# A fused graph layer and Mamba block: graph read, norm and projections two slots sooner and spread, softplus of the second pair later, the last pair's correction beside the silu

### What does this kernel compute?

```python
x = x + (adj @ (layernorm(x) @ W) + bias)                       # graph layer
h = layernorm(x) @ W_fc1.T + b_fc1                              # 256 -> 512
u, z = split(h @ W_in.T)                                        # 1024 channels each
u = silu(causal_conv4(u) + conv_b)
dt, B, C = split(u @ W_xproj.T, [32, 48])
delta = softplus(dt @ W_dt.T + b_dt)
# for each step t and channel d, with 16 states:
#   h = exp(delta*A) * h + (delta*u) * B ;  y = sum(h * C)
y = (y + u * D) * silu(z)
x = x + (y @ W_out.T) @ W_fc2.T + b_fc2
```

### What does the change do?

Only slot numbers change. The graph products of a chunk end, and its read, mean, variance, reciprocal root and normalisation run, two slots sooner. The projections u, the convolutions c and the projections z begin one or two slots sooner, with wider gaps. The dt products of the last two pairs are one slot sooner. The second pair's softplus (g = 1) is two slots later in all three steps. The last pair (g = 3) keeps its ScalarE step in slot 24, but its correction moves from slot 27 to 38 and its GpSimd step from 29 to 40; the silu is issued in slot 37, as before. `AT_SKIP` of the last output pair moves from 7 to 6. `gnn_schedule` is computed from these numbers, so the graph products are shared out anew.

```diff
-AT_SKIP = (39, 40, 4, 7)
+AT_SKIP = (39, 40, 4, 6)
 AT_OUT = (7, 8, 9, 10)
 AT_STORE = 12
-AT_GEND = 7
-AT_GREAD = 10
-AT_G = 12
-AT_MEAN = 11
-AT_VAR = 14
-AT_RSTD = 15
-AT_XN = 17
+AT_GEND = 5
+AT_GREAD = 8
+AT_G = 10
+AT_MEAN = 9
+AT_VAR = 12
+AT_RSTD = 13
+AT_XN = 15
 AT_HOLD = 14
-AT_U = (19, 20, 23, 26)
-AT_C = (22, 25, 28, 31)
-AT_Z = (29, 32, 34, 35)
-AT_UREAD = (20, 22, 25, 28)
-AT_CREAD = (24, 27, 30, 33)
-AT_ZREAD = (31, 34, 36, 36)
+AT_U = (17, 19, 22, 25)
+AT_C = (20, 24, 27, 30)
+AT_Z = (28, 31, 33, 35)
+AT_UREAD = (18, 21, 24, 27)
+AT_CREAD = (22, 26, 29, 32)
+AT_ZREAD = (30, 33, 35, 36)
 AT_SILU = 37
...
-AT_DT = (50, 51, 14, 17)
-AT_DTREAD = (51, 53, 15, 18)
-AT_SP = (51, 1, 16, 24)
-AT_FIX = (54, 4, 19, 27)
-AT_ADD = (56, 6, 21, 29)
+AT_DT = (50, 51, 13, 16)
+AT_DTREAD = (51, 53, 14, 17)
+AT_SP = (51, 3, 15, 24)
+AT_FIX = (54, 6, 18, 38)
+AT_ADD = (56, 8, 20, 40)
```

### What does the profiler show before the change?

One profiled execution on the slowest core, in us unless ns is written; L12 is line 12 of the kernel. 1 busy time (PEld: TensorE's weight loads), 2 busy tenths in 40 slices (PEclk: granted clock), 3 DMA queues, 4 the chain that ended last, 5 costly groups with the idle time before them and its releaser, 6 DMA issues.

```text
span 4650.4 us, 86685 instructions
## 1 busy us (share of the span) xinstructions
PE 4296.5 (92%) x22400; PEld 3631.6 (78%) x22400; DVE 4128.6 (89%) x5136; ACT 3493.5 (75%) x9388; POOL 3822.2 (82%) x3211
## 2 busy tenths in 40 slices
PE   7999999999999999999999999999999999999974
PEld 6878888787878878787887878788787878878753
DVE  6039999999999999999999989999999999999999
ACT  2058877777887777788777878878787887878785
POOL 1048889888888988888898888889888888888887
PEclk9899999999999999999999999999999999999976
DMA  6443343344333334433333444333344333334300
GB/s 237 156 157 127 122 132 119 115 150 140 125 119 132 119 119 150 138 127 119 129 119 122 150 131 131 122 119 123 129 150 129 129 122 122 125 129 150 98 1 5
DMA packets 311109, 585.93 MB, mean 126 GB/s; under 512 B 34736, under 2 KB 34992, under 8 KB 309968
## 3 DMA queue, kind: packets, MB, share of 16 engines
q1 hardware_dynamic: 310480, 578.99, 38.1%
HBM read 562.08 MB, written 16.78 MB: 124 GB/s over the span
## 4 chain that ended last, share of the span: by engine, by line
PE 41%; POOL 19%; issue 17%; DVE 14%; ACT 8%; DVEq 1%; DMA 0%; POOLq 0%; ACTq 0%; SPq 0%
POOL bx L459 14%; PE g L1074 13%; PE m L1175 9%; PE m L1202 9%; DVE hx L860 8%; PE y L1094 5%; DVE pr L869 3%; POOL pr L474 2%; ACT bc L738 2%; ACT hx L605 2%; PE m L1224 1%; PE m L1127 1%; POOL delta L495 1%; PE m L1119 1%; POOL bx L466 1%
## 5 line engine op out<-in xcount | busy, mean ns | idle before, releaser
L860 DVE TENSOR_TENSOR_SCAN hx<-hx,bx 128x512 f32<-128x512 f32 x2048 | 2494.8, 1218 | 184.2 <-ACT hx L605 171.4
L459 POOL TENSOR_TENSOR bx<-du,bc 128x1024 f32<-128x1024 f32 x1024 | 2435.3, 2378 | 81.5 <-DVE hx L860 65.0
L1074 PE MATMUL g<-adj_sb,sup_sb 128*128 128x256 f32 x8192 | 1972.3, 386 | 1.4 <-DVE x1n L849 1.1
L605 ACT ACTIVATE hx<-delta,a_neg 128x256 f32<-128x256 f32 x4096 | 1789.7, 469 | 66.2
L1074 PEld LDWEIGHTS g<-adj_sb,sup_sb 128*128 128x128 f32 x8192 | 1526.8, 194 | 211.7 <-issue 21.2
L869 DVE TENSOR_TENSOR pr<-hx,bc 128x512 f32<-128x512 f32 x2048 | 1378.1, 673 | 74.9 <-PE y L1094 74.9
L1094 PE MATMUL y<-ident,pr 128*128 128x128 f32 x5632 | 778.9, 282 | 128.0 <-POOL pr L474 74.5
L1094 PEld LDWEIGHTS y<-ident,pr 128*128 128x128 f32 x5632 | 682.0, 145 | 234.6 <-POOL pr L474 99.4
L474 POOL TENSOR_TENSOR pr<-pr 128x512 f32<-128x512 f32 x640 | 815.6, 1274 | 11.6 <-DVE pr L869 10.9
L601 ACT ACTIVATE state<-hx 128x2 f32<-128x2 f32 x2044 | 339.7, 166 | 580.6 <-DVE pr L869 559.4
L1175 PE MATMUL m<-uraw,taps 128*128 128x256 f32 x2048 | 466.9, 380 | 41.3 <-ACT u L647 41.3
(11 more groups left out here) (96 smaller groups left out, 3187.2 us busy)
## 6 DMA issues: line engine op xcount, KB each, us to landing
adj_sb<-adj_g SPq DMA_DIRECT2D x1024, 256.0 KB, 2.8
sup_sb<-support SPq DMA_DIRECT2D x1024, 256.0 KB, 3.3
delta<-x_tok SPq DMA_DIRECT2D x16, 512.0 KB, 3.8
support<-ysb SPq DMA_DIRECT2D x16, 512.0 KB, 2.9
xin<-x_fm SPq DMA_DIRECT2D x32, 256.0 KB, 2.6
out<-ob SPq DMA_DIRECT2D x32, 256.0 KB, 2.0
bc<-w_in_t SPq DMA_DIRECT2D x2, 2048.0 KB, 11.0
bx<-w_out SPq DMA_DIRECT2D x2, 1024.0 KB, 9.4
```

The lines of the kernel that those rows point to most:

```text
L459: pool.tensor_tensor(bx[:, k:k + 2, :].rearrange("p s (a t) -> p (s a) t", a=2), v, bc[:, 0, np_:np_ + 2, :].rearrange("p s (a t) -> p (s ...
L605: ins = act.activation(hx_bank[i % HX_RING][:, a * T:(a + 1) * T], delta[:, d, :], ACT.Exp, scale=a_neg[:, n:n + 1])
L860: dve.tensor_tensor_scan(hx, hx, bx[:, i % BX_RING, :], 0.0, ALU.mult, ALU.add).then_inc(scan_done, 1)
L1074: ins = pe.matmul(g_bank[:, f * T:(f + 1) * T], sup_sb[:, r % RING, kt % KL * F + f * P:kt % KL * F + (f + 1) * P], adj_sb[:, r % RING, kt ...
```

### What were the times without the change?

| | before |
|---|---|
| time, median of 3 runs (lowest to highest) | 4654.78 us (4651.02 to 4660.83) |
| time of the profiled execution | 4652.19 us |
| its span | 4650.4 us |
| TensorE busy | 4296.5 us (92%) |
| VectorE busy | 4128.6 us (89%) |
| GpSimd busy | 3822.2 us (82%) |
| ScalarE busy | 3493.5 us (75%) |
| granted TensorE clock, mean | 0.968 |
| chain that ended last | PE 41%, POOL 19%, issue 17%, DVE 14%, ACT 8% |

### What did the forecast say?

No single engine was taken to limit the kernel, but a relay inside each of 32 chunks. Correction 32 x 1.5, plus 15 for spacing, minus 15 for the earlier graph end gave 48 us: 4655 becomes 4607 us, range 4560 to 4655.

### Did it help?

The kernel needs nearly the same time, 0.19% less.

| | before | after |
|---|---|---|
| time, median of 16 runs each | 4651.02 us | 4642.15 us |
| lowest to highest | 4646.26 to 4660.83 us | 4636.26 to 4648.28 us |
| ratio to before | | 0.9981 (95%: 0.9975 to 0.9987) |
| granted TensorE clock, mean | 0.968 | 0.958 |

The change makes the kernel 0.19% faster, 9 us, where 48 us were forecast.

The account below looks back on a forecast made before the run.

Parts of the forecast that it names:

- The allowance for the earlier graph end: Over the whole run, 15 us set against the change for the earlier graph end and new small collisions.
- strongest case for the other side: At the graph read, beside the output products: VectorE waits about 1 us a chunk for TensorE, giving 4685 us; slower 0.13.
- The silu stand-still: Slots 38 and 39: the last pair's correction falls before the scan's 3.00 us wait behind the silu; up to 3.00 us free.
- Half of it would count, 48 us: Last pair's correction: of up to 3 us VectorE time saved a chunk, half counts, 1.5 us in each of 32 chunks.
- The wider spacing, 15 us: Projections: wider spacing cuts VectorE's transpose waits (74.9 us) and TensorE's waits for the convolution's reads (41.3 us), 15 us from both.
- The rival of collisions on VectorE: Rival theory from the experiments: VectorE lost the gain colliding with GpSimd, mainly in the third pair's correction, 0.8 us a chunk.

### Why was the prediction wrong?

**The main cause.** The change let the graph products end two slots sooner, together with the read that needs them, but left the output products in slots 7 to 10. Before, all sixteen output products stood between the last graph product and the mean's product, and TensorE reached the mean without a gap; after, only eight do (8 x 0.43 = 3.4 us less). TensorE now waits for VectorE's graph read 31 times, 111.4 us in all, and 386 us fall at the lower clock instead of 303. With the end of the products alone put back by two slots, and everything else of the change kept, the kernel took 4542.0 us instead of 4642, 2.35% less than before. The early end of the products thus ate 100 us of the 114 us that the rest of the change was worth.

The wait at the read is the largest part of that, 111.4 against 6.5 us. A second part goes with it: TensorE's idle stretches of over 1 us at the start of a loop turn were 38.7 us before, 73.4 us after, and 36.9 us with the end put back. Why these grow when the products end early stays open. The end put back also shares the products over two slots more, so it is shown that the early end costs 100 us, and argued from the waits that the gap at the read is most of it.

**The allowance for the earlier graph end: the step that failed.** The prediction set 15 us against the change for the earlier graph end and small collisions. The early end alone cost 100 us. Its strongest case for the other side did name a wait at the graph read, about 1 us a chunk, but made VectorE wait for TensorE. It was TensorE that waited for VectorE, 3.6 us each time on average, and the clock fell after it. The order of the slot numbers showed this ahead of time: after the last graph products TensorE's own list held only sums and four turning transposes in slots 5 and 6 and eight output products in slots 7 and 8, and then the mean in slot 9 with a wait for slot 8 of VectorE. That the time still fell into the stated range (4560 to 4655 us) is luck: this cost was set 85 us too low, and the gain of the earlier and wider steps too low as well.

The Trainium skill, "TensorE: Matmul & The Clock Gate", section "What's actually happening", says that the engine drops to 1.2 GHz when it has been idle and is let back to 2.4 GHz by activity. The trace agrees: after the idle stretch the granted clock of the next four us is 0.57, the mean's two products take 2.08 instead of 1.03 us, and the clock is 1.00 again in the four us behind them.

**The silu stand-still: filled, as forecast.** The prediction said that the last pair's correction would fill the 3.00 us in which VectorE waits behind the silu, however slow it ran there. It did: that wait is 0 us in the middle chunks of the changed kernel, while the correction takes 1.58 and 1.39 us on average in slots 38 and 39, against 2.27 and 0.77 us in slots 27 and 28 before. All waits of the scan for the exponentials fell from 171.4 to 57.7 us.

**Half of it would count, 48 us: mis-sized.** With the last pair's correction moved alone the kernel took 4653 us against 4656, no difference (ratio 0.9985 to 1.0006). VectorE's wait for TensorE's transposes rose from 74.9 to 132.6 us: what VectorE saves in a stretch that TensorE leads, it waits there. With the graph read, norm and projections moved as well, the same move cost about 14 us (and the second pair's later softplus about 20 us) while the gap was open, and both together gained about 13 us once it was closed; the 14 and the 13 us are hardly clear of noise. In these kernels a gain on VectorE was worth nothing until TensorE had room. The second pair's cost goes with the wait at the read: without its move that wait is 82.6 us instead of 111.4 us. Its correction now falls in slots 6 and 7, in which TensorE has no graph products left, so VectorE's work there delays the read; that is argued from the order. Why the last pair's move costs 14 us with the gap open was not isolated.

**The wider spacing, 15 us: far too small.** The earlier graph read, norm and projections, without the moves of the second and last pair's softplus, took 4609 us with the gap and 4555 us without it, 47 and 100 us below before. The two waits that the prediction named shrank: TensorE's for the convolution's reads from 41.3 us to 0.2 us with the gap and 24.8 us without it, VectorE's for the transposes from 74.9 us to 42.9 and 11.2 us. The prediction took most of the gain from the correction; it lay in this block. Which part of the block brings it, the spacing of the projections, the two slots more for the graph products in the kernels without the gap, or the third pair's softplus and the dt products one slot sooner, was not isolated.

**The rival of collisions on VectorE.** The change also moves the third pair's correction from slot 19 to 18, and there it became slower (1.49 instead of 0.67 us), with a GpSimd product running beside it. Put back to slot 19, where it took 1.09 us, the kernel took 4649 us, no faster. And in the kernel of 4542 us it takes 2.08 us. A row that got slower is not yet a cause: VectorE waits for the transposes later in the same stretch (1.18 us in slot 27, 1.70 us in slot 33).

**The start.** The first scan begins 6.35 us later (316.16 against 309.81 us), so the loop gained 16 us and the start gave 6 back. Worked out from the slot numbers, the schedule hands TensorE 114 instead of 103 graph products of the second chunk before the first one is scanned, 11 x 0.43 = 4.7 us more in a stretch that TensorE leads. With the end of the products put back, and so 103 again, the first scan began at 313.04 us, so this explains about half of it; the other half stays open.

### What carries over to other kernels?

When a stage is moved forward in a software pipeline, write down for the engine that leads what it still has to do between its last piece for that stage and its first piece that needs the answer; if other work that used to lie between stays where it was, the move opens a gap. A gain on the engine that does not lead is worth what the leading engine lets through, here nothing alone, and about 13 us with the rest moved and the gap closed. When a large change moves little, look in the list of waits for one that was not there before, and undo that one number.

### What did the runs show of the hardware?

- Time at the lower clock overstates what the clock costs. With the graph products through slot 6 it fell by 112 us (386 to 274 us), half of which would be 56 us of TensorE's work; but TensorE was busy only 22 us less (4294.8 to 4272.9 us, 22400 matmul records each), since part of the time at the lower level is time in which it stands idle. The other 77 us of the gain are idle time.
- VectorE's correction (two inputs in SBUF, 128 x 512) takes 0.67 to 0.68 us wherever no GpSimd instruction overlaps it, and up to 2.3 us where one does: in the timeline of before it took 2.28 us from 2126.22 us on. GpSimd's timeline of the same kernel at that place:

```profile
2125.59 2.36 POOL L459 TENSOR_TENSOR bx<-du,bc 128x1024 f32<-128x1024 f32 x1
```

  The Trainium skill, "SBUF — State Buffer", section "Who interferes with whom", says that a VectorE instruction with two SBUF inputs contends with a GpSimd instruction that reads SBUF, and calls what they share an exclusive lock. The trace agrees: the correction began while that product ran and ended 0.55 us after it (2128.50 against 2127.95 us), near the 0.67 us that it takes alone.
